# The end of a linear attention: batch 1's last output tiles summed in PSUM, a root mean square for each batch, integer weights loaded after the last projection

## The edit

- Head 30's tiles of batch 1 stay in four PSUM banks (`SUM_O`), where VectorE used to add them to `proj`. Four products of the identity with `proj` of batch 1, in plain float32, add the earlier heads' sum to the same banks, and head 31's tiles of batch 1 close them. `add_projection` reads batch 1 from these banks. Eight adds on VectorE fall away.
- Sums of squares, root and reciprocal are made by batch (`mean_squares`, `root`, `inverse_root`), those of batch 0 ahead of the values of batch 1. Gating and low part of batch 1 move from `body(HEADS)` of VectorE into `add_projection`, at tiles 2 and 3.
- On ScalarE the last Silu moves behind the high part of the values of batch 0, and a Sqrt of one column stands right behind it.
- The high parts of the first integer weights move from the norm into ScalarE's tail, between the two roots. Their loads on SyncE wait for the last gate product (`z_made`) instead of the last output tile. The second product of stage D waits for all eight scaled sums (`rows_read`), as its bank is one of `SUM_O`.

```diff
+                        if not coded and is_int(t, 0) and half == 0 and k == 1:
+                            rows_read(e)
...
-                early[3, "scalar"] = first_parts
+                early["int highs"] = first_parts
...
-            LAST_O = (S_B, S_B + 1, V_B, Y2_B)
-            TAIL_O = (O_B, X_B, Y2_B, Z_B)
+            SUM_O = (O_B, X_B, Y2_B, Z_B)
+            LAST_O = (S_B, Y_B, V_B, S_B + 1)
+            RMS_B = (S_B + 1, S_B)
+            BODY_ADDED = (STEPS - 3) * 4
...
+                def out_product(b, i, bank, start, stop):
+                    three(e, banks[bank][:], y_h[:, b, chunk(i)], y_l[:, b, chunk(i)], o_hi, o_lo,
+                          start, stop, True).then_inc(c["o_made"], 1)
...
+                def mean_squares(b, bank):
+                    e.wait_ge(c["sq_done"], STEPS - 1 + b)
+                    for i in range(CHUNKS):
+                        op = e.matmul(banks[bank][:, 2 * i:2 * i + 2], sum_sq[:, b, chunk(i)], ones,
+                                      start=True, stop=True)
+                    op.then_inc(c["rms_made"], 1)
...
-                    out_tile(a - 1, 1, 0)
+                    e.wait_ge(c["y_ready"], STEPS - 2)
+                    e.wait_ge(c["o_added"], BODY_ADDED)
+                    out_product(1, 0, SUM_O[0], True, False)
+                    e.wait_ge(c["unit_out"], HEADS * 8 - 1)
+                    e.wait_ge(c["summed"], STEPS * 3)
+                    out_product(1, 1, SUM_O[1], True, False)
                     values(a, 0)
+                    for i in (2, 3):
+                        out_product(1, i, SUM_O[i], True, False)
                     scores(a, 1, 2)
                     turn_values(a, 1)
-                    e.wait_ge(c["unit_out"], HEADS * 8)
-                    e.wait_ge(c["summed"], STEPS * 3)
-                    for i in range(1, CHUNKS):
-                        out_tile(a - 1, 1, i, TAIL_O[i], CHUNKS)
+                    e.wait_ge(c["s_scaled"], STEPS * 4 - 2)
+                    mean_squares(0, RMS_B[0])
+                    e.wait_ge(c["y_ready"], STEPS - 1)
+                    e.wait_ge(c["o_lo"], HEADS)
+                    e.wait_ge(c["s_scaled"], STEPS * 4)
+                    out_product(0, 0, LAST_O[0], True, True)
+                    e.wait_ge(c["y_done"], STEPS - 1)
+                    out_product(0, 1, LAST_O[1], True, True)
+                    e.wait_ge(c["v_ready"], STEPS)
+                    out_product(0, 2, LAST_O[2], True, True)
+                    e.wait_ge(c["rms_sqrt"], 1)
+                    out_product(0, 3, LAST_O[3], True, True)
+                    e.wait_ge(c["o_added"], BODY_ADDED + 2)
                     values(a, 1)
                     for i in range(CHUNKS):
-                        out_tile(a, 0, i, TAIL_O[i], CHUNKS)
-                    e.wait_ge(c["sq_done"], STEPS)
-                    e.wait_ge(c["o_added"], (STEPS - 1) * 4 - 2)
-                    for i in range(TILES):
-                        op = e.matmul(banks[X_B][:, 2 * i:2 * i + 2], sum_sq[:, i // 4, chunk(i % 4)], ones,
-                                      start=True, stop=True)
-                    op.then_inc(c["rms_made"], 1)
-                    e.wait_ge(c["o_added"], (STEPS - 1) * 4)
+                        e.matmul(banks[SUM_O[i]][:], identity[:], proj[:, CHUNKS + i, :], start=False, stop=False,
+                                 skip_group_check=True)
+                    mean_squares(1, RMS_B[1])
+                    e.wait_ge(c["y_ready"], STEPS)
                     for i in range(CHUNKS):
-                        out_tile(a, 1, i, LAST_O[i], CHUNKS)
+                        out_product(1, i, SUM_O[i], False, True)
...
-                        e.wait_ge(c["summed"], h * 6 + 6)
-                        nonlinear(ACT.Silu, cv_whole[:, 1, :])
+                        if not is_int(h, HEADS - 1):
+                            e.wait_ge(c["summed"], h * 6 + 6)
+                            nonlinear(ACT.Silu, cv_whole[:, 1, :])
+
+                def root(b):
+                    e.wait_ge(c["rms_made"], b + 1)
+                    e.activation(rms[:, b * CHUNKS:(b + 1) * CHUNKS], banks[RMS_B[b]][:, 0:2 * CHUNKS:2], ACT.Sqrt,
+                                 bias=eps[:], scale=1.0 / (HEADS * P)).then_inc(c["rms_sqrt"], 1)
+
+                def tail(a):
+                    values_high(a, 0)
+                    e.wait_ge(c["summed"], STEPS * 3)
+                    nonlinear(ACT.Silu, cv_whole[:, 1, :])
+                    e.activation(root_of_eps, eps[:], ACT.Sqrt)
+                    scores_high(a, 1, 0)
+                    scores_high(a, 1, 1)
+                    squares(a, 0)
+                    out_high(a, 0)
+                    o_high(a)
+                    values_high(a, 1)
+                    scores_high(a, 1, 2)
+                    root(0)
+                    early["int highs"](e)
+                    squares(a, 1)
+                    out_high(a, 1)
+                    root(1)
...
+                def tail(a):
+                    values_low(a, 0)
+                    scores_scaled(a, 1, 0)
+                    scores_scaled(a, 1, 1)
+                    scores_low(a, 1, 0)
+                    scores_low(a, 1, 1)
+                    gated(e, a, 0)
+                    out_low(e, a, 0)
+                    scores_scaled(a, 1, 2)
+                    o_low(a)
+                    values_low(a, 1)
+                    add_output(e, a, 0, 0, LAST_O[0])
+                    scores_low(a, 1, 2)
+                    for i in range(1, CHUNKS):
+                        add_output(e, a, 0, i, LAST_O[i])
...
-                e.wait_ge(c["rms_sqrt"], 1)
-                e.reciprocal(rms_inv, rms).then_inc(c["rms_ready"], 1)
-                e.wait_ge(c["rms_ready"], 1)
+
+            def inverse_root(e, b):
+                at = slice(b * CHUNKS, (b + 1) * CHUNKS)
+                e.wait_ge(c["rms_sqrt"], b + 1)
+                e.reciprocal(rms_inv[:, at], rms[:, at]).then_inc(c["rms_ready"], 1)
+                e.wait_ge(c["rms_ready"], b + 1)
 
             def add_projection(e, t):
-                if t >= CHUNKS:
-                    add_output(e, HEADS - 1, 1, t - CHUNKS, LAST_O[t - CHUNKS])
-                e.wait_ge(c["o_added"], (STEPS - 1) * 4 + max(t - CHUNKS + 1, 0))
-                e.scalar_tensor_tensor(out=acc[:, t, :], in0=proj[:, t, :], scalar=rms_inv[:, t:t + 1],
-                                       in1=acc[:, t, :], op0=ALU.mult, op1=ALU.add).then_inc(c["rms_used"], 1)
+                b, i = divmod(t, CHUNKS)
+                if i == 0:
+                    inverse_root(e, b)
+                if t == 2:
+                    gated(e, HEADS - 1, 1)
+                if t == 3:
+                    out_low(e, HEADS - 1, 1)
+                if b:
+                    e.wait_ge(c["o_made"], (STEPS - 1) * 4 + i + 1)
+                else:
+                    e.wait_ge(c["o_added"], BODY_ADDED + i + 1)
+                e.scalar_tensor_tensor(out=acc[:, t, :], in0=banks[SUM_O[i]][:] if b else proj[:, t, :],
+                                       scalar=rms_inv[:, t:t + 1], in1=acc[:, t, :], op0=ALU.mult, op1=ALU.add
+                                       ).then_inc(c["rms_used"], 1)
...
-                                   lambda e: e.wait_ge(c["o_made"], STEPS * 4), False)
+                                   lambda e: e.wait_ge(c["z_made"], HEADS * 4), False,
+                                   rows_read=lambda e: e.wait_ge(c["rms_used"], TILES))
```

More of the change, by code:

```diff
@@ L1456, in build @@
             rms, rms_inv, ones = cut_f(TILES), cut_f(TILES), cut_f(2)
-            sigmoid_of_eps = cut_f(1)
+            sigmoid_of_eps, root_of_eps = cut_f(1), cut_f(1)
             close()
@@ L1653, in out_tile @@
                         e.wait_ge(c["o_lo"], a + 1)
-                    if late(o * 4 + i, ring):
-                        e.wait_ge(c["o_added"], o * 4 + i + 1 - ring)
-                    three(e, banks[bank][:], y_h[:, b, chunk(i)], y_l[:, b, chunk(i)], o_hi, o_lo,
-                          True, True).then_inc(c["o_made"], 1)
+                    if late(o * 4 + i, 1):
+                        e.wait_ge(c["o_added"], o * 4 + i)
+                    out_product(b, i, O_B, True, True)
+                def mean_squares(b, bank):
[4 more added lines that the diff above has]
+                    op.then_inc(c["rms_made"], 1)
                 def turn_sums(first, last):
@@ L1833, in body @@
                     a = h - 1
+                    if not units:
+                        tail(a)
+                        return
                     if attend:
@@ L1907, in body @@
                         nonlinear(ACT.Sigmoid, gate_f[:, 0, :], banks[X_B][:])
-                        e.wait_ge(c["summed"], h * 6 + 6)
-                        nonlinear(ACT.Silu, cv_whole[:, 1, :])
+                        if not is_int(h, HEADS - 1):
[22 more added lines that the diff above has]
+                    root(1)
```

(29 more changed lines are left out.)

21 lines of the change are left out of this document (5 added, 16 removed).

## The program it belongs to

```python
x = L0_attn_hidden_states                                   # 2 x 512 x 512
x = _layernorm(x + _L0_attn_ref(x, ...))                    # stage A, softmax attention
x = _layernorm(x + _L0_ffn_ref(x, ...))                     # stage B, weights from a codebook
x = _layernorm(x + _L1_attn_ref(x, ...))                    # stage C, linear attention
x = _layernorm(x + _L1_ffn_ref(x, ...))                     # stage D, integer weights
...
def _L1_attn_ref(hidden_states, qkv_w, out_w, gate_w, norm_w):
    qkv = silu(hidden_states @ qkv_w.T)                     # 32 heads of 128: q, k and v
    ...                                                     # decayed causal attention
    xf = attn                                               # b, s, 4096: the heads side by side
    xf = xf * rsqrt(mean(xf * xf, axis=-1) + EPS)           # one number per token, over all heads
    gate = sigmoid(hidden_states @ gate_w.T)
    return gate * (norm_w * xf) @ out_w.T
...
def _qlinear(x, w_int, scale):                              # in _L1_ffn_ref
    return einsum('bsd,hd->bsh', x, w_int.astype(x.dtype) * scale)
```

## The kernel as it stood

| | us |
|---|---|
| median of 3 runs | 2968.83 |
| lowest, highest | 2968.3, 2976.14 |
| the profiled execution | 2972.34 |
| its span, first to last instruction | 2970.5 |
| TensorE, VectorE busy | 2877.0, 2098.3 |
| ScalarE, GpSimd busy | 1376.0, 1936.1 |
| mean granted TensorE clock | 0.986 |

### One profiled run, no edit

The page is one execution under the profiler, slowest core; times in us unless marked ns, Lnnn a source line. Parts: engine busy times, 40 slices in busy tenths (PEclk is TensorE's granted clock), DMA queues, the critical chain, the costliest instruction groups (busy, mean ns, idle before and its releaser), DMA issues.

```text
span 2970.5 us, 61799 instructions
## 1 busy us (share of the span) xinstructions
PE 2877.0 (97%) x21852; PEld 2487.7 (84%) x21852; DVE 2098.3 (71%) x4128; ACT 1376.0 (46%) x2543; POOL 1936.1 (65%) x2054
## 2 busy tenths in 40 slices
PE   7999999999999999999999799999999999999898
PEld 6888888888889998989998688888888888887686
DVE  4676666766787777767776677777777777777656
ACT  3454444544322222212221577766777667776322
POOL 7777777777777777777774666666666666664000
PEclk9999999999999999999999899999999999999899
DMA  3121112111233333333321211111111111110111
GB/s 98 39 46 24 24 39 45 27 36 10 64 89 90 89 83 83 86 78 83 87 78 32 59 45 49 42 50 48 43 49 42 49 46 46 48 44 18 53 53 36
DMA packets 173494, 159.61 MB, mean 54 GB/s; under 512 B 53168, under 2 KB 137264, under 8 KB 173328
## 3 DMA queue, kind: packets, MB, share of 16 engines
q1 hardware_dynamic: 117552, 91.06, 10.5%
q10 hardware_dynamic: 15552, 56.63, 5.6%
q0 software_dynamic: 40224, 9.60, 4.5%
HBM read 150.50 MB, written 6.68 MB: 53 GB/s over the span
## 4 chain that ended last, share of the span: by engine, by line
PE 92%; DVE 6%; ACT 1%; issue 1%; DMA 0%; DVEq 0%; SPq 0%; ACTq 0%
PE bank L438 24%; PE bank L440 23%; PE bank L439 23%; PE bank L1019 18%; PE bank L600 2%; DVE bf_code L1258 1%; DVE acc L1210 1%; PE bank L1621 1%; DVE plain_code L1313 1%; DVE stats L256 0%; DVE x_lo L246 0%; ACT plain_a L669 0%; PE bank L1003 0%; PE bank L329 0%; DMA acc<-in_x_dram 0%
## 5 line engine op out<-in xcount | busy, mean ns | idle before, releaser
L838 POOL DMA_INDIRECT gathered_rows<-in_codebook_dram,codes_at x1232 | 1221.6, 992 | 377.0 <-issue 374.6
L1019 PEld LDWEIGHTS bank<-bf_code 128*128 128x128 bf16 x10560 | 590.7, 98 | 15.6 <-issue 11.6
L1019 PE MATMUL bank<-bf_code 128*128 128x128 bf16 x10560 | 599.7, 219 | 2.5 <-DVE bf_code L1258 2.5
L2118 POOL TENSOR_TENSOR rounded_c<-plain_c,rounded_c 128x256 fp32r<-128x256 f32 x448 | 371.9, 860 | 210.6 <-ACT rounded_c L1768 210.6
L438 PE MATMUL bank<-rounded_c 128*128 128x512 f32 (+3 forms) x1152 | 424.5, 368 | 9.0 <-ACT plain_c L1780 4.5
L440 PE MATMUL bank<-rounded_c 128*128 128x512 f32 (+3 forms) x1152 | 416.9, 362 | 0.0
L439 PE MATMUL bank<-rounded_c 128*128 128x512 f32 (+3 forms) x1152 | 415.8, 361 | 0.0
L438 PE MATMUL bank<-rounded_a 128*128 128x512 f32 (+3 forms) x768 | 275.8, 359 | 10.6 <-DVE rounded_a L773 8.2
L1152 ACT ACTIVATE fp_code<-plain_code,row_shift 128x1024 f16<-128x1024 int32 x110 | 126.2, 1147 | 333.5 <-DVE bf_code L1258 291.0
L438 PEld LDWEIGHTS bank<-rounded_c 128*128 128x128 f32 x1152 | 217.6, 189 | 75.0 <-ACT plain_c L1780 28.7
L439 PE MATMUL bank<-rounded_a 128*128 128x512 f32 (+3 forms) x768 | 268.4, 350 | 0.0
(11 more groups left out here) (164 smaller groups left out, 5894.7 us busy)
## 6 DMA issues: line engine op xcount, KB each, us to landing
plain_code<-in_picked_rows_dram ACTq DMA_DIRECT2D x108, 512.0 KB
plain_c<-in_qkv_w_dram SPq DMA_DIRECT2D x96, 256.0 KB, 3.0
gathered_rows<-in_codebook_dram,codes_at POOLq DMA_INDIRECT x1232
plain_a<-in_w_q_dram SPq DMA_DIRECT2D x8, 1024.0 KB, 5.4
plain_a<-in_w_o_dram SPq DMA_DIRECT2D x8, 1024.0 KB, 5.5
plain_c<-in_gate_w_dram SPq DMA_DIRECT2D x32, 256.0 KB, 3.1
plain_c<-in_decay_dram SPq DMA_DIRECT2D x32, 256.0 KB, 2.6
plain_c<-in_out_w_dram SPq DMA_DIRECT2D x32, 256.0 KB, 2.6
```

The source lines that it names most:

```text
L838: e.indirect_dma_start(gathered_rows[0:m, t % 2, k, c * CODE:(c + 1) * CODE], None, codebook, bass.IndirectOffsetOnAxis(ap=codes_at[0:m, t ...
L1019: op = e.matmul(banks[G_BANK + q % PICK_RING][:, g * P:(g + 1) * P], row_hot[:, q // 2 % 2, b, at:at + P], part[:, b, :], start=(b == 0 an ...
L2118: op = e.tensor_tensor(cw_lo[g][:, w, :, :].rearrange("p c n -> p (c n)"), src(g)[:, i * HALF_K * P:(i + 1) * HALF_K * P], cw_hi[g][:, w, ...
```

## Timing with the edit

Run time stayed within half a per cent, down by 0.28%.

The changed kernel takes 2964.93 us (median of 10 runs, 2959.46 to 2970.82) against 2974.12 (2968.3 to 2977.62) for the kernel before beside it: ratio 0.9972, 95% interval 0.9963 to 0.9980. The mean of the three is 0.9980, or 6.0 us; the forecast was 6.3 us, and less than 0.3%.

A forecast was written before the change was run, and what follows sets the result against it. TensorE is busy 97% of the span, but in this tail VectorE's path to and from the first scaled sum counts. -6.0 + 0.2 - 0.5 = -6.3 us, giving 2966.0 profiled, 2962.5 expected; 8-in-10 range 2957 to 2969.

The forecast's parts named there:

- the last rival: Batch 0's root does not leave early because one wait still needs batch 1: about no change, 2968.8 us; chance 0.04.
- the 1.4 us of adds: VectorE, first scaled sum to first integer product: two adds removed, 1.4 us; gating, low part and second inverse added, 1.4.
- The first scaled sum, -6.0: VectorE's first scaled sum into acc starts at 2748.3 in place of 2754.34, 6.0 us earlier.
- The walk: The prediction's rebuilding of the tail, engine by engine, under the new queues with the durations of before.
- TensorE late: First rival: a 3.5 us low-clock stretch across tiles, values or identity products loses 1.3 to 1.9 us; chance 0.17.
- the prediction's own sign: Stated test in the tail: the prediction is wrong if the granted clock falls between 2744 and 2755.
- the third rival: ScalarE's table switches hold it for twice their row, moving everything after 2735.7 by 2.6 us: 2965.1 us; chance 0.03.
- 15.2 + 0.2 = 15.4: First scaled sum to first integer product: VectorE's length stays 15.2 us, plus 0.2 lost waiting at the closing tile.
- The second half, -0.5: Second half of the norm: two more adds dropped from VectorE; 0.5 us taken, between nothing and 1.7 saved.
- The fourth rival: Two low-clock stretches, from 2771.00 and after 2780.60, about 1.7 us each, leave the path: gain 9.7, 2959 us; chance 0.13.
- Costed at nothing: Parts priced at zero, among them the early integer-weight loads and their high parts on ScalarE, 1.93 us under cover.
- Rival slower: Lower clock from batch 0's tiles to the closing tile: 8.7 us late, 2.7 net slower, 2971.5 us; chance 0.05.

The follow-up runs named there:

- Late root: Changed kernel with batch 0's sum of squares and root moved back behind batch 1's values products; ratio to the kernel before 0.9999.
- Adds on VectorE: Changed kernel with VectorE again adding batch 1's eight tiles to `proj` and no identity products; 2969.98 us, ratio to the kernel before 0.9996.
- early scores: Changed kernel with batch 0's values product ahead of head 30's first tiles and the one-column Sqrt dropped; 2963.93 us, ratio to the kernel before 0.9980.
- Two identities: Changed kernel with each of the four identity products made twice; ratio to the kernel before 0.9998.
- fill: Changed kernel with matmuls that nothing reads put into TensorE's idle stretches of the tail; ratio to the kernel before 0.9958, again 0.9968.
- late weights: Changed kernel with the first integer weights' loads waiting for the last output tile again and their high parts in the norm; ratio to the kernel before 0.9989.

## Review

### Why the prediction was right, and where it was not

**Time.** 6.3 us were forecast, 8.3, 4.5 and 5.3 measured (0.9972, 0.9985 and 0.9982 of 2969 to 2974), all within 0.3% and within the range (2957 to 2969 us; 2962.5 was the time to expect, 2964.57 to 2966.62 are the medians). The tail alone gives less: 236.03 less 233.37, 230.65 and 231.91 is 2.66, 5.38 and 4.12, on average 4.1. The rest of the mean of 6.0 isn't in the tail; each ratio is uncertain by some 3 us, and whether any of it is real stays open. So the number came out better than its terms, and in part by luck.

**The mechanism** held: without the early root no gain is left. Late root puts back everything, and gives the time of the last rival, no change. But the early root is not the whole gain. Adds on VectorE keeps it, and no gain can be measured there either: its first scaled sum is 4.90 us ahead of before's, its first integer product only 2.94, and the sums in PSUM are the other 2.41 of the 5.35 at full clock over the tiles. The forecast has them only as the 1.4 us of adds that pay for gating and low part.

**The first scaled sum, -6.0, was too much.** At full clock it is 19.87 - 14.35 = 5.5. The walk had ScalarE's score parts start as soon as the one-column Sqrt ends, 4.63 us after the last turn; they start at 5.18, since they wait for the values of batch 0 on TensorE, which still read the scores' buffer. That wait was missing from ScalarE's queue; the 0.49 of idle is its row, and early scores shows that it, not the table loads, holds the scores.

**TensorE late,** the first rival, then took 1.25 and 1.38 us more in two of the three profiles. Its price was 1.3 to 1.9, and the idle time ahead was as forecast, 0.68 and 0.98; that so short an idle time speaks against a fall, as the text had it, was wrong. By the prediction's own sign, a clock that falls between 2744 and 2755, it was wrong on this path in those two (some 2744.5 to 2749 in the times of before). The place was another: the stretch struck the tiles ahead of the first scaled sum, not gating or the closing tile.

**Table loads** cost 1.28 and no more, which settles the third rival: the activations follow after 0.01 us. The Trainium skill, "ScalarE: Activation LUTs", section "What ACT_TABLE_LOAD costs", would add 1.38 each; no row here shows it.

**From the first scaled sum on:** 15.2 + 0.2 = 15.4 was forecast, 15.38 to 15.52 measured. The four identity products were put at 3.7 and take 3.65, and TensorE and VectorE reach the closing tile together. Two identities shows that this was no luck of the rounding: the cover is nil. The 0.2, though, is partly luck. It was put to the closing tile, where VectorE loses only 0.07 to 0.08 (0.11 to 0.12 between the reciprocal and the sum, against 0.04 for batch 0); 0.14 to 0.28 goes to the scaled sum that runs beside GpSimd (1.01, 1.02 and 0.88 in the three profiles, against 0.74 alone), a term that the walk doesn't have.

**The second half, -0.5, was wrong.** The step between the two starts is 11.05 before and 12.32, 11.04 and 12.26 after: in two profiles a double low stretch lies under the first 24 integer products, where before, in both profiles, a single one lies. The text named the risk and took a value between two cases that don't include this third. The fourth rival priced these stretches and the one at the second start at 1.7 each; fill, which takes them off the path, finds 11.05 - 9.45 = 1.6 and 189.9 - 188.35 = 1.55. That rival's sizes were right, but the change itself doesn't bring it about: in its three profiles the stretch under the first products never goes, and the one at the second start goes once (188.36 to the end).

**Costed at nothing.** The early loads indeed gain nothing against before, but the text named only ScalarE's cover. Left where they were, they would have cost the new order 2.49 us on VectorE: with the norm 4 to 5 us earlier, loads that were in time before are late. They are part of the price of the early root.

**Rival slower.** Three low stretches on end didn't occur in the tail of any of the profiles; two did, under the integer products.

### What to carry to other kernels

Where one wait is pulled ahead, list every other transfer that was in time only because of that wait, and pull it along. Read gains in a tail from a fixed event just ahead of it: with the same code ahead, the tail started up to 14.6 us apart. Where TensorE idles some tenths of a microsecond to a few microseconds between pieces of a dependent tail, unread products in the gaps took 3.1 to 5.8 us off the tail here and made it repeat to 0.05 us.

### What the runs showed of the hardware

Idle times of 0.68 and 0.98 us ahead were followed by the lower clock in two executions and by the full clock in a third of the same program.

A scaled sum that reads `proj` and acc, both in SBUF, takes 0.74 us alone and 1.01 where GpSimd's square sum (2748.04, 1.27 long) runs as it starts (2748.85). In late weights it starts nearer to the end of that sum and takes 0.86:

```profile
2748.87 0.86 DVE L2168 SCALAR_TENSOR_TENSOR acc<-plain_c,acc 128x512 f32<-128x512 f32 x1
```
```profile
2747.91 1.27 POOL L2209 TENSOR_TENSOR plain_c<-plain_c 128x512 f32<-128x512 f32 x1 [7.75 <-ACT plain_c L1836]
```

The overlaps are 0.46 and 0.31 us and the growth 0.27 and 0.12: the overlap less 0.19 in both, and less 0.18 to 0.20 in all eleven profiles in which the two overlap. In late root GpSimd is done long before, and the same sum takes 0.74. The Trainium skill, "SBUF — State Buffer", section "SBUF: two separate sides", has a VectorE operation with two SBUF inputs wait until a GpSimd operation that reads SBUF is done; these rows agree, with the sum held until 0.19 us before GpSimd's recorded end.
